# Sums of squares folded on VectorE ahead of one product, and a half-height product padded to full height, in a fused state-space and expert layer

### What is the reference?

```python
y = _ssd(x * dt[..., None], dt * A, Bm, Cm)      # the recurrent scan
y = y + D[None, None, :, None] * x
hg = y.reshape(b, l, D_IN) * silu(gate)          # D_IN = 512
var = mean(hg * hg, axis=-1)                     # sum of 512 squares for each token
y = hg * rsqrt(var + EPS) * norm_w
s = y @ out_proj_w.T                             # 512 -> 256
out = x + s * silu(ffn(xn))
```

### What was edited?

VectorE gets a new step `sum`, one ahead of `mid` of the next tile (for tiles 7 and 15 between their `norm` and `tail`): it adds the four blocks of `SQ` into one 128 by 128 tile, which TensorE then multiplies by the column of ones once instead of four times. The top level's products read all 128 partitions of `XS` and `GM`; for this ScalarE writes zeros once to partitions 64 to 127 of each of the two `XS` buffers, in `head` of tiles 0 and 1.

```diff
@@ tile_steps @@
     for unit in units[:1]:
         steps += unit
+    if u > 0:
+        steps.append(("sum", t - 1, 0))
     steps.append(("mid", t, 0))
...
     if not early:
-        steps += [("norm", t, 0), ("tail", t, 0)]
+        steps += [("norm", t, 0), ("sum", t, 0), ("tail", t, 0)]
@@ buffers @@
+        SQS = GJUNK
@@ act_step, head @@
                     if t == 0:
                         act.wait_ge(scattered, 16 * TILES)
+                    if t < 2:
+                        nc.scalar.activation(XS[par][64:, TOP, 0:DIN].rearrange("p (r d) -> p r d", d=DM),
+                                             ZERO[64:, 0:DM].unsqueeze(1).to_broadcast([P - 64, DIN // DM, DM]), ACT.Copy)
                     nc.scalar.activation(XS[par][:, SUF, DIN:], heads_of(DT, t), ACT.Copy)
@@ pe_step, mid @@
-                                               lhsT=XS[par][0:64, TOP, blk * P:(blk + 1) * P],
-                                               rhs=GM[par][0:64, TOP, 64:], start=True, stop=True)
+                                               lhsT=XS[par][:, TOP, blk * P:(blk + 1) * P],
+                                               rhs=GM[par][:, TOP, 64:], start=True, stop=True)
@@ pe_step, tail @@
-                    pe.wait_ge(sq_made, t + 1)
-                    for blk in range(HB):
-                        ins = nc.tensor.matmul(bank[:, DM:DM + 1], lhsT=SQ[:, blk, :], rhs=CONST[:, C_ONE, 0:1],
-                                               start=(blk == 0), stop=(blk == HB - 1))
-                    ins.then_inc(a_written, 1)
+                    pe.wait_ge(sq_summed, t + 1)
+                    nc.tensor.matmul(bank[:, DM:DM + 1], lhsT=SQS, rhs=CONST[:, C_ONE, 0:1], start=True,
+                                     stop=True).then_inc(a_written, 1)
@@ dve_step @@
+                if kind == "sum":
+                    dve.wait_ge(sq_made, t + 1)
+                    nc.vector.reduce_sum(SQS, SQ.rearrange("p b t -> p t b"), AX.X).then_inc(sq_summed, 1)
```

More of the change, by code:

```diff
@@ L116 @@
           "tx": (1, 0), "gu": (0, 2), "dn": (1, 0), "fy": (0, 0),
-          "rn": (0, 0), "load": (0, 0), "fin": (0, 0), "last": (0, 0)}
+          "sum": (0, 0), "rn": (0, 0), "load": (0, 0), "fin": (0, 0), "last": (0, 0)}
 ORDER = [*range(HB, BLOCKS), *range(HB)]
@@ L353, in mixer_moe_kernel @@
         rows_in = [[sem(f"rows_in{par}_{j}") for j in range(PAIRS)] for par in range(2)]
-        gd_ready, w0_ready, hg_ready, sq_made, p_chain, y_chain = sems(
-            "gd_ready w0_ready hg_ready sq_made p_chain y_chain")
+        gd_ready, w0_ready, hg_ready, sq_made, sq_summed, p_chain, y_chain = sems(
+            "gd_ready w0_ready hg_ready sq_made sq_summed p_chain y_chain")
         o_stored = sems("o_stored0 o_stored1")
```

### Where does the old version spend its time?

How to read it: one execution, slowest core, us unless ns; L and a number is a source line. 1 busy time by engine, 2 the same in 40 slices (tenths; PEclk the granted TensorE clock), 3 DMA queues, 4 the chain that set the end, 5 groups by cost and what they waited for, 6 DMA issues and landing times. The chain is left out here.

```text
span 488.2 us, 7643 instructions
## 1 busy us (share of the span) xinstructions
PE 417.5 (86%) x2506; PEld 340.5 (70%) x2506; DVE 310.7 (64%) x675; ACT 197.9 (41%) x490; POOL 215.8 (44%) x252
## 2 busy tenths in 40 slices
PE   0779376609999999999999999999989999998862
PEld 0775123409888797988788899788678878987752
DVE  4504975244598483769598664649687666667578
ACT  1552359310642626342633635442633662262100
POOL 3200471373018271718236455508236447776840
PEclk9999669757999999999999999999999999999785
DMA  8940126622464555776575563856575624313695
GB/s 274 287 118 1 49 104 230 203 83 88 142 178 167 178 182 180 186 225 186 186 209 194 155 211 118 222 187 173 178 213 186 159 99 127 108 57 100 193 349 188
DMA packets 56055, 81.43 MB, mean 167 GB/s; under 512 B 4720, under 2 KB 34416, under 8 KB 55888
## 3 DMA queue, kind: packets, MB, share of 16 engines
q1 hardware_dynamic: 54144, 75.81, 50.8%
q0 software_dynamic: 1872, 5.13, 2.9%
HBM read 64.37 MB, written 16.56 MB: 166 GB/s over the span
## 5 line engine op out<-in xcount | busy, mean ns | idle before, releaser
L577 POOL TENSOR_TENSOR ARENA<-ARENA 128x512 f32<-128x512 f32 (+1 forms) x80 | 105.1, 1323 | 7.8 <-ACT ARENA L782 2.8
L1009 PEld LDWEIGHTS BANK<-ARENA 128*128 128x128 f32 x736 | 87.6, 197 | 22.7 <-ACT ARENA L818 16.1
L1009 PE MATMUL BANK<-ARENA 128*128 128x128 f32 x736 | 89.1, 280 | 16.5 <-ACT ARENA L818 15.9
L629 POOL DMA_INDIRECT gate_rows<-ARENA x23 | 23.0, 998 | 155.8 <-DVE ARENA L1307 67.5
L899 PE MATMUL BANK<-ARENA,W_MAIN 128*128 128x512 f32 x160 | 80.5, 655 | 11.4 <-DVE ARENA L1206 11.4
L1187 DVE SCALAR_TENSOR_TENSOR ARENA<-BANK,CONVC,ARENA 128x511 f32<-128x511 f32 (+2 forms) x72 | 53.6, 748 | 28.1 <-ACT ARENA L725 15.9
L1042 DVE TENSOR_TENSOR ARENA<-ARENA,BANK 128x256 f32<-128x256 f32 (+1 forms) x128 | 57.5, 449 | 17.0 <-POOL ARENA L643 11.9
L899 PEld LDWEIGHTS BANK<-ARENA,W_MAIN 128*128 128x128 f32 x160 | 32.6, 213 | 49.4 <-issue 33.9
L1042 DVE TENSOR_TENSOR BANK<-BANK,ARENA 128x512 f32<-128x512 f32 (+1 forms) x80 | 50.6, 639 | 16.2 <-PE BANK L948 11.4
L957 PE MATMUL BANK<-ARENA 128*128 128x128 f32 x384 | 47.4, 280 | 2.8 <-POOL ARENA L577 2.2
L957 PEld LDWEIGHTS BANK<-ARENA 128*128 128x128 f32 x384 | 44.2, 192 | 4.1 <-issue 2.4
(11 more groups left out here) (130 smaller groups left out, 674.5 us busy)
## 6 DMA issues: line engine op xcount, KB each, us to landing
ARENA<-source_rows SPq DMA_DIRECT2D x96, 144.0 KB, 2.9
ARENA<-in_w_gate SPq DMA_DIRECT2D x23, 512.0 KB, 4.0
ARENA<-in_w_up SPq DMA_DIRECT2D x23, 512.0 KB, 4.9
ARENA<-in_w_down SPq DMA_DIRECT2D x23, 512.0 KB, 6.3
source_rows<-ARENA SPq DMA_DIRECT2D x16, 288.0 KB
ARENA<-in_x SPq DMA_DIRECT2D x8, 512.0 KB, 7.6
ARENA<-x_by_expert SPq DMA_DIRECT2D x23, 129.0 KB, 6.1
ARENA<-gate_rows SPq DMA_DIRECT2D x4, 512.0 KB, 8.2
```

The costliest lines, as they stand in the source:

```text
L577: nc.gpsimd.tensor_tensor(out=XS[par][rows, out_slot, 0:DIN].rearrange("p (a h) -> p a h", a=HD), in0=E2[par][rows, out_slot, :].unsqueeze ...
L629: pool.indirect_dma_start(out=g_dram, out_offset=bass.IndirectOffsetOnAxis(ap=TOKENS[:, t:t + 1], axis=0), in_=FY[par], in_offset=None).th ...
L1009: ins = nc.tensor.matmul(bank[:, f * P:(f + 1) * P], lhsT=WEXP[:, slot, at:at + P], rhs=FXT[par][:, j, :], start=(j == 0), stop=(j == DK - 1))
```

### How fast was the old version?

| | |
|---|---|
| median of three runs | 488.84 us |
| the profiled execution, its own time | 490.0 us |
| its span, first to last instruction | 488.2 us |
| TensorE (PE) busy | 417.5 us, 86% |
| VectorE (DVE) busy | 310.7 us, 64% |
| ScalarE (ACT) busy | 197.9 us, 41% |
| GpSimd (POOL) busy | 215.8 us, 44% |
| mean granted TensorE clock | 0.936 |

### What was expected?

PE, busy 86% of the span, was taken to bound the kernel until the handover at 446.71 us. Products 7.5 + padding 1.6 - 0.3 - 0.6 for the sum = 8.2 us, so 488.84 - 8.2 = 480.6 us; 8-in-10 range 477.5 to 484.8.

### Did it help?

New time over old: 0.9883, so faster.

The changed kernel takes 482.84 us in the median (481.74 to 484.42, 7 runs), the kernel before 488.84 us beside it; the ratio is 0.9883, 95% interval 0.9863 to 0.9902. That is 4.8 to 6.7 us less by the interval; the forecast was 8.2 less. The profiled execution took 481.9 us (span 479.8), that of before 490.0 (488.2). One run of experiment 8 took 2233.78 us, where its other eleven lie between 487.14 and 491.94; it is left out.

What follows compares the result with a forecast made beforehand.

Steps and rivals of the forecast that it cites:

- the forecast's own range: Whole kernel: the main forecast's outcome band, 478.5 to 483 us, given chance 0.60.
- three conditions that I set for being wrong: Sum over 1.2 us; PE's waits ahead of L977 or L1009 up over 2 us in all; handover moved under 7 us.
- Part 1, price of the products: Tails, products with ones: six of eight matmuls go, saving 0.61 us a tile, 7.5 us in all.
- Part 2, the edges: Top-level product in mid: padding removes idle edges around the 64-partition group, 0.23 us in seven tiles, 1.6 us in all.
- Part 3, "I take 0.69 us": VectorE's sum of the squares: assumed to take 0.69 us, bounds 0.6 and 0.85 us.
- The slow form that I had priced as a rival: VectorE's strided sum: at four times the price, 2.8 us, nine places lose 19 us, giving 499 us; chance of slower 0.05.
- Tiles 2 and 6: -0.3 us together: Mids without a VectorE hole: the sum delays PE's L1009 some 0.15 us instead of its starting 0.23 earlier.
- The sum fits in that hole. Free: Mids of tiles 1, 4, 5, 9: VectorE's wait for GpSimd's L643, 0.78 us in tile 1, covers the sum at no cost.
- For tiles 13 and 14 it may be a few tenths: VectorE ahead of the sum: waiting for ScalarE's squares costs perhaps a few tenths of a us in these tiles.
- The handover, "446.7 to 438.0": ScalarE's copy of the last tile's sources (L782, tile 15) should come near 438.0 us instead of 446.7.
- The end, +0.6 us: After the last tile's sources are copied out, the last sum stands on the chain between two `fin` steps, adding 0.6 us.
- partly given back: Rival: seven tiles lose 0.35 us more each and the handover 0.9, giving 484.0 us; range 483 to 487.8, chance 0.20.

Runs made afterwards that it cites:

- experiment 8: Changed kernel with a second, unused VectorE sum of 96 columns ahead of the real one: 491.06 us, ratio 1.0022 to the kernel before.
- experiment 1: Kernel before with only the padded top-level product and its zeros, no sum on VectorE: 486.57 us, ratio 0.9955 to the kernel before.
- experiment 3: Changed kernel with ScalarE storing the squares token by token, so VectorE's sum reads without a step: 483.5 us, ratio 0.9887 to the kernel before.
- experiment 4: Changed kernel with the sum one place earlier on VectorE, behind `fy` and ahead of `gu`: 480.87 us, ratio 0.9834 to the kernel before.
- experiment 6: Changed kernel with norm 12 set ahead of pair 14 and head 14 on ScalarE, in tile 13 alone: 483.4 us, ratio 0.9893 to the kernel before.
- experiment 7: Changed kernel with the four old products kept and no sum in tiles 7 and 15: 481.56 us, ratio 0.9863 to the kernel before.
- experiment 5: Changed kernel with VectorE's sum written as two adds, 256 columns in place, then 128: 498.29 us, ratio 1.0187 to the kernel before.

### Why was the prediction right, and where it wasn't?

The sign, the rival's order of size and the range held (482.84 in 477.5 to 484.8), and the time lies in what I called the forecast's own range. But the working earns less than that: two of three conditions that I set for being wrong were met. Counted from tile 0, the handover moved by 5.67 us, not by 7 or more, and PE's waits ahead of L977 and L1009 grew by 1.5 + 0.6 = 2.1 us. The gain came from larger savings and a larger part given back.

- *Part 1, price of the products.* 0.61 us a tile forecast, 0.67 measured (0.14 left of 0.81). I kept two products at 0.101 us; in the steady pace they take 0.07.
- *Part 2, the edges.* The step "eight at 0.112 and no edges" held in kind. The size was 0.33 us, and it paid in nine tiles, not seven: 2.9 us instead of 1.6. Tiles 1, 4, 5, 8 and 9 gave nothing, as forecast; tiles 2 and 6 would have given 0.3 if the sum had not been there. By the rule on few rows in the Trainium skill, "TensorE: Matmul & The Clock Gate", Why this matters for your kernels, it would have given 0; experiment 1 shows 2.2 us.
- *Part 3, "I take 0.69 us".* 1.04 measured, outside my bounds of 0.6 to 0.85. The slow form that I had priced as a rival at four times the time (2.1 us more) was there at a sixth of that, 0.35 us more: a step of 512 bytes makes the read 1.5 times as long (experiment 3). The rule of the Trainium skill, "SBUF — State Buffer", Specifications, that a crossing to a new line has a price, agrees with that in kind.
- *"Tiles 2 and 6: -0.3 us together", tile 10 keeps its gain.* This failed. Against the 0.94 to 1.01 us that experiment 4 gets there they lost 0.95, 0.91 and 0.60. I had looked at the slack of 0.48 us ahead of L1009 only, but L977's product, ahead of it, needs VectorE's output too. The table by stretch for tile 2's period, before and after (length, then busy time of PE, PEld, DVE, ACT and POOL, PEclk, DMA share, GB/s):

```profile
169.74:196.48 26.74, 26.74 (x182) 22.83 (x181) 14.56 (x34) 12.72 (x33) 13.00 (x15) 1.00 0.56 180
```

```profile
165.56:192.31 26.75, 26.23 (x175) 22.27 (x174) 16.46 (x36) 12.81 (x33) 13.02 (x15) 1.00 0.56 175
```

PE was busy throughout and is so no more: 0.3 us of wait ahead of L983 and 0.2 ahead of L1013 are new. PE's busy time fell by 0.51 us, where 0.94 us of work is gone. The rest of 0.4 us stands at the same two waits: in experiment 4's tile 2 L983's product starts 0.16 us before the end of the one ahead of it, as neighbours without a wait do, and this overlap is lost at a wait. By starts, L983 comes 0.48 us later after tile 2's first product than in experiment 4, and L1013 0.95. Experiment 4 wins these tiles back.
- *"The sum fits in that hole. Free" in tiles 1, 4, 5 and 9.* Nearly in tile 1 (0.57 of 0.61); 4, 5 and 9 gave 0.26, 0.49 and 0.50.
- *Tile 7.* I had PE waiting 0.36 us in tail 7. It waits 0.57, by the longer sum: the same mechanism, a term mis-sized by 0.2 us.
- *"For tiles 13 and 14 it may be a few tenths" (VectorE's wait for `sq_made`).* In tile 13 it is 3.05 us, for norm 12 stands behind pair 14's eight exps (3.34 us) and `head` 14. It could be seen ahead of time, as ScalarE's list has the pair in front of the norm. But experiment 6 shows that this wait isn't what made the handover late.
- *The handover, "446.7 to 438.0".* Of its 8.95 us, 3.28 are the start of the execution. 1.34 are lost between tile 14's first product and the handover: PE has moved ahead, and VectorE and GpSimd have not followed as far. Padding alone, with no sum in it, loses 0.55 there already. What exactly ends last in tiles 13 and 14 I haven't settled; GpSimd's Y0 is the next one in tile 13.
- *The end, +0.6 us.* +0.52 by the trace. The sum itself takes 0.93 us of the chain (experiment 7), so the agreement is partly luck.
- *Part 4, zeros, 0.* They delayed nothing: from GpSimd's first scatter to tile 0's first top-level product it is 61.4 us, and was 61.9.

Together: 1.6 + 7.5 should have been 2.9 + 8.7, and the 0.3 that I took off should have been 4.6 in the tiles and 1.3 at the handover. The rival "partly given back" told what happened: in its seven tiles (1, 2, 4, 5, 6, 9, 10) the change stays 1.9 us under the forecast, where it had 2.5, and at the handover 1.3, where it had 0.9. That the total still fell into the forecast's own range is in part luck, as larger savings and larger losses nearly met. I should have given it more than 0.20, since it was the same event as the forecast with the sum at another price.

### What carries over to other kernels?

Work moved from the busiest engine to one at 64% isn't free if that engine stands in the same loop: price it by doubling it once, and read the price tile by tile. Here 0.82 us more of VectorE cost 0.70 to 0.77 us in each of eight tiles and nothing in the others. Look at the granted clock before you divide: in two of these kernels waits of PE were followed by 3.4 us at the lower level, which is a cost on top. Where it is queued matters more than its length: the same instruction set one place ahead, into a wait that exists, was worth 2 us. And compare traces from the first instruction that the change can touch, since the start of an execution alone moved by 3.3 us here.

### What did the runs show of the hardware?

- A reduction of 4 x 128 f32 takes 1043 ns read at a step of 512 bytes and 679 read along. ScalarE's square of 512 columns takes 622 ns written along and 1137 written at steps: the step costs 0.36 us to read on VectorE and 0.52 us to write on ScalarE.
- VectorE's adds with both sources in SBUF don't run beside GpSimd's products: a pair takes 0.75 us when GpSimd stands still, up to 3.49 when it works without a gap. The trace of before had the sign of it. By line, shortest, median and longest in ns of the same 256-column form:

```profile
L1319 DVE SCALAR_TENSOR_TENSOR ARENA<-ARENA x23: 407/419/1487, 143.8 to 447.5; 128x256 f32<-128x256 f32 x23
```

  A form that takes 419 ns as a rule and 1487 at times is waiting inside its own duration, and no view of waits shows that. Each of the six that take 1.48 us starts 0.51 us behind the start of a GpSimd product of L577, which itself takes 1.71 to 1.72 us in place of 1.27. One of 418 ns lay inside a GpSimd root (L635, 2.3 us), so not every instruction of GpSimd does it. The 848 ns mean that I used as an upper bound is a mixture of this kind: nine of the sixteen take 677 to 686 ns, seven 952 to 1486, each of these beside products of L577.
- After waits of PE of 3.3 to 3.4 us (experiment 5, tiles 1, 5, 9), and of 0.51, 1.69 and 0.20 us within 9 us (experiment 8, tile 9), the granted clock was at 0.50 for 3.4 us. The work of such a stretch took 1.0 to 1.6 us more.
- Eight products on 64 partitions between products on 128 cost 0.33 us more than the same eight padded to 128.
